# Graph and expert network, first linear stage: loop of one group, search read from PSUM, loads further ahead, expert rows zeroed in the second sum

## What was changed

- The loops of the first stage take one group in each iteration. `left` and `kept` have one half instead of two, `x` has four in place of two.
- x is loaded two groups ahead, in one DMA for 500 rows; the raw weights have two halves and are loaded one group ahead. The stores of x + h_self are one DMA a group, those of `kept` two.
- The products of the four tiles have a PSUM bank each, and the first round of the search reads them there, no longer from `h`.
- x is added to the product by TensorE (a matmul with the identity, 256 columns) and no longer by GpSimd; `xs` is stored out of `h`.
- The 32 writes of zeros to the expert rows move out of the first stage, to ScalarE's queue in `second_sum`: 7 ahead of its loop, one in each of the 25 iterations. A buffer of zeros for them is set there by VectorE.

```diff
-        x = sb("a_x", [SUB, 2, PER, D])
+        XRING = 4
+        x = sb("a_x", [SUB, XRING, PER, D])
...
-        raw = sb("a_raw", [128, KD, D])
+        raw = sb("a_raw", [128, 2, KD, D])
...
-        hp = [pb(f"a_hp{i}", [128, 512]) for i in range(2)]
+        hp = [pb(f"a_hp{j}", [128, 512]) for j in range(PER)]
...
-            with engine.Fori(m * HALF, (m + 1) * HALF - (1 if ends_here else 0)) as two:
-                body(two * 2 + 1, 1)
-                body(two * 2 + 2, 0)
+            start, end = max(first, 1 + m * E0), min(last, 1 + (m + 1) * E0)
+            with engine.Fori(start, end) as g:
+                body(g)
...
+                def load_x(g):
+
+                    apart(sp, x_in, (g - 1) * 16, S["started"])
+                    apart(sp, hp_done, (g - (XRING - 1)) * PER, S["started"])
+                    sp.dma_start(half(x, g), rows_of(A["x"], g)).then_inc(x_in, 16)
 
                 def load_raw(g, m):
+
+                    apart(sp, raw_in, (g - 1) * 16, S["started"])
                     apart(sp, rest_done, g, S["started"])
...
+                def store_xs(g):
+
+                    apart(sp, h_done, g * PER + 2 * PER, S["started"])
+                    apart(sp, xs_out, g * 16, S["started"])
+                    sp.dma_start(rows_of(M["xs"], g), half(h, g)[:, :, 0:D]).then_inc(xs_out, 16)
+
+                def store_kept(g, n):
+
+                    apart(sp, kept_out[n], g * 16, S["started"])
+                    apart(sp, kept_done, g * PER + (2 * n + 2), S["started"])
+                    sp.dma_start(rows_of(M["kept"], g, 2 * n, 2), kept[:, 2 * n:2 * n + 2, :]).then_inc(kept_out[n], 16)
+
+                def group(g, m, more=True):
                     if more:
-                        load_x(g + 1, 1 - n)
+                        load_x(g + 2)
+                    if m is not None:
+                        load_raw(g + 1, m)
+                    store_xs(g - 1)
+                    if not isinstance(g, int) or g > 1:
+                        store_kept(g - 2, 1)
                     zero_sums(g)
-                    zero_slots(g)
-                    for j in range(PER):
-                        store_kept(1 - n, g * PER + (j - PER), j)
+                    store_kept(g - 1, 0)
...
-                        for k in range(KD):
-                            last = nc.tensor.matmul(hp[j % 2][0:SUB, :], xT[:, j, k, :], w[:, k, :], start=k == 0, stop=k == KD - 1)
-                        last.then_inc(hp_done, 1)
+                        pe.wait_ge(left_done, g * OF_GROUP + (j // 2 * 2 * ROUNDS + j % 2 + 1))
+                        nc.tensor.matmul(hp[j][0:SUB, :], xT[:, j, 0, :], w[:, 0, :], start=True, stop=False)
+                        nc.tensor.matmul(hp[j][0:SUB, 0:D], T["ident"][0:SUB, 0:SUB], slot_of(x, g, j), start=False, stop=False)
+                        nc.tensor.matmul(hp[j][0:SUB, :], xT[:, j, 1, :], w[:, 1, :], start=False, stop=True).then_inc(hp_done, 1)
...
-                    nc.gpsimd.tensor_tensor(xs[:, j, :], x[:, n, j, :], h[:, n, j, 0:D], ALU.add).then_inc(x_free, 1)
...
+                def largest(g, pair, r):
+
+                    for i in range(2):
+                        j = 2 * pair + i
+                        if r == 0:
+                            apart(dve, h_done, g * PER + (j + 1 + PER), S["started"])
+                        else:
+                            apart(dve, left_done, replaced(g, j, r - 1), S["started"])
+                        nc.vector.max(top[:, j, :], left[:, j, :] if r else hp[j][0:SUB, D:2 * D]).then_inc(top_done, 1)
...
+                def group(g, more=True):
+                    largest(g - 1, 0, 0)
+                    norm(g)
+                    for r in range(1, ROUNDS):
+                        largest(g - 1, 0, r)
+                    for r in range(ROUNDS):
+                        largest(g - 1, 1, r)
+                    if more:
+                        statistics(g + 1)
...
+        zeros = sb("c_zeros", [128, 4 * (D + META)])
...
+                def zero_slots(n):
+                    rows = M["buf"][bass.ds(n * ZERO, ZERO) if not isinstance(n, int) else slice(n * ZERO, n * ZERO + ZERO), :]
+                    act.dma_start(rows.rearrange("(p j) c -> p (j c)", j=4), zeros[:, :]).then_inc(zeroed, 16)
+
+                act.wait_ge(zeros_set, 1)
+                for n in range(G, zero_chunks):
+                    zero_slots(n)
                 with act.Fori(0, G) as g:
+                    zero_slots(g)
```

More of the change, by code:

```diff
@@ L234, in first_linear @@
         tp = [pb(f"a_tp{i}", [128, 512]) for i in range(2)]
-        hp = [pb(f"a_hp{i}", [128, 512]) for i in range(2)]
-        x_in = [[sem(f"a_x_in{n}_{j}") for j in range(PER)] for n in range(2)]
+        hp = [pb(f"a_hp{j}", [128, 512]) for j in range(PER)]
+        x_first = [sem(f"a_x_first{j}") for j in range(PER)]
+        x_in = sem("a_x_in")
         consts_in = sem("a_consts_in")
         edges_in = sem("a_edges_in")
-        x_free = sem("a_x_free")
         stats_done = sem("a_stats_done")
@@ L254, in first_linear @@
         kept_done = sem("a_kept_done")
-        kept_out = [[sem(f"a_kept_out{n}_{j}") for j in range(PER)] for n in range(2)]
-        xs_out = [sem(f"a_xs_out{j}") for j in range(PER)]
+        kept_out = [sem(f"a_kept_out{n}") for n in range(PER // 2)]
+        xs_out = sem("a_xs_out")
         raw_in = sem("a_raw_in")
@@ L271, in first_linear @@
         ROUNDS = TOPK // 8
-        ZERO = 128 * 4
         PLANNED = 8
-        zero_chunks = E1 * P.slots // ZERO
-        assert zero_chunks * ZERO == E1 * P.slots and zero_chunks >= G
+        OF_GROUP = PER * ROUNDS
         def piece_of(matrix, e):
@@ L284, in expert_of, with rows_of, replaced, groups_of @@
             return nc.s_assert_within(g - (1 + m * E0), 0, E0 - 1, skip_runtime_bounds_check_because="the group is one of this matrix")
[L286 to L294, removed]
-            with engine.Fori(m * HALF, (m + 1) * HALF - (1 if ends_here else 0)) as two:
-                body(two * 2 + 1, 1)
-                body(two * 2 + 2, 0)
[L298 to L309, removed]
+        def rows_of(dram, g, first=0, count=PER):
+            at = g * GRP + first * SUB
+            return dram[slice(at, at + count * SUB) if isinstance(g, int) else bass.ds(at, count * SUB), :].rearrange("(j p) d -> p j d", p=SUB)
+        def replaced(g, j, r):
+            return g * OF_GROUP + (OF_GROUP + j // 2 * 2 * ROUNDS + 2 * r + j % 2 + 1)
+        def groups_of(engine, m, body, first=1, last=G):
+            start, end = max(first, 1 + m * E0), min(last, 1 + (m + 1) * E0)
+            with engine.Fori(start, end) as g:
+                body(g)
         with nc.Block() as block:
@@ L315, in _ @@
                 for j in range(PER):
-                    sp.dma_start(x[:, 0, j, :], x_t[j]).then_inc(x_in[0][j], 16)
+                    sp.dma_start(x[:, 0, j, :], A["x"][j * SUB:(j + 1) * SUB, :]).then_inc(x_first[j], 16)
                 sp.dma_start(w[:, :, :], A["w_first"].rearrange("(k p) n -> p k n", p=128)).then_inc(consts_in, 16)
+                sp.dma_start(x[:, 1, :, :], rows_of(A["x"], 1)).then_inc(x_in, 16)
                 sp.dma_start(dst_i[:, :], A["dst"]).then_inc(edges_in, 16)
-                for j in range(PER):
-                    sp.dma_start(x[:, 1, j, :], x_t[PER + j]).then_inc(x_in[1][j], 16)
                 sp.dma_start(T["src"][:, :], A["src"]).then_inc(edges_in, 16)
+                sp.wait_ge(x_in, 16)
+                sp.dma_start(x[:, 2, :, :], rows_of(A["x"], 2)).then_inc(x_in, 16)
                 sp.wait_ge(set_up, 4)
@@ L327, in zero_sums @@
                     sp.dma_start(rows.rearrange("(p j) c -> p (j c)", j=PER), zeros[0:SUB, 0:PER * (D + 1)]).then_inc(zeroed, 16)
[L329 to L336, removed]
@@ L344, in load_raw @@
                     apart(sp, rest_done, g, S["started"])
[L345 to L359, removed]
-                    if more:
-                        load_x(g + 1, 1 - n)
-                    zero_sums(g)
-                    zero_slots(g)
-                    for j in range(PER):
-                        store_kept(1 - n, g * PER + (j - PER), j)
-                sp.sem_inc(rest_done, 1)
-                for m in range(len(names)):
-                    each_group(sp, m, lambda g, n: group(g, n, m, True), lambda g, n: group(g, n, m, False))
+                    sp.dma_start(half(raw, g), A[f"L0_ffn_{names[m]}"][bass.ds(expert_of(g, m), 1), :, :].rearrange("e (k p) n -> p (e k) n", p=128)).then_inc(raw_in, 16)
@@ new lines, in group @@
+                def group(g, m, more=True):
+                    if more:
+                        load_x(g + 2)
[4 more added lines that the diff above has]
+                        store_kept(g - 2, 1)
+                    zero_sums(g)
+                    store_kept(g - 1, 0)
+                sp.sem_inc(rest_done, 2)
+                load_raw(1, 0)
+                group(1, 0)
@@ L370, in _ @@
```

(160 more changed lines are left out.)

31 lines of the change are left out of this document (9 added, 22 removed).

## What the kernel has to compute

```python
# first layer; feat = layernorm(x), n = 12500, 212500 edges
h_self  = feat @ W_self
h_neigh = feat @ W_neigh
h_sparse = keep the 32 largest of each row of h_neigh, zero elsewhere
summed = segment_sum(h_sparse[src], dst)
x = x + h_self + summed / max(deg, 1)
# second layer: dense layer of 8 experts, weights W1, W2, Wo (8 x 256 x 256 each)
# third layer: segment_sum(rows[src] * edge_weight, dst), linear, batch norm, relu
# fourth layer: 8 experts, each with a buffer that is zero where no row was sent
```

## Where the time went without the edit

| | before |
|---|---|
| median of 3 runs | 6993.98 us |
| the profiled execution: its time, its span | 6987.14 us, 6985.6 us |
| mean granted TensorE clock | 0.842 |
| busy share TensorE, VectorE, ScalarE, GpSimd | 74%, 49%, 29%, 62% |
| DMA | 794.08 MB, mean 114 GB/s |
| gathers of the second sum (line 1469), on GpSimd | 1664, 1579.1 us busy, 949 ns each; idle before them 661.6 us, of it 488.9 us "issue" |
| writes of zeros to the expert rows (line 331) | 32, 520 KB each |

### Profiler output for the unedited kernel

The page is one execution under the profiler, slowest core; times in us unless marked ns, Lnnn a source line. Parts: engine busy times, 40 slices in busy tenths (PEclk is TensorE's granted clock), DMA queues, the critical chain, the costliest instruction groups (busy, mean ns, idle before and its releaser), DMA issues. The chain is left out here.

```text
span 6985.6 us, 109847 instructions
## 1 busy us (share of the span) xinstructions
PE 5159.7 (74%) x24068; PEld 4059.7 (58%) x24069; DVE 3391.4 (49%) x9183; ACT 2051.0 (29%) x3664; POOL 4323.4 (62%) x4452
## 2 busy tenths in 40 slices
PE   5454799999898999989989555555555555446998
PEld 2122677777777777777777344444444444335998
DVE  6572455545455555455545233333233233686675
ACT  2220343444443444434445000000000000344665
POOL 4445666566665665656651677777777777564554
PEclk7776899999999999999999777777777777556999
DMA  4334344344343443433431444444444444563221
GB/s 135 124 133 118 93 103 108 98 101 109 99 106 98 101 109 100 106 101 100 108 98 50 130 137 136 137 137 137 137 139 137 133 139 137 155 168 109 78 65 40
DMA packets 456766, 794.08 MB, mean 114 GB/s; under 512 B 85501, under 2 KB 322495, under 8 KB 456556
## 3 DMA queue, kind: packets, MB, share of 16 engines
q0 software_dynamic: 212096, 505.03, 28.3%
q1 hardware_dynamic: 231835, 274.37, 12.4%
q10 hardware_dynamic: 12625, 12.80, 0.6%
HBM read 594.17 MB, written 199.97 MB: 114 GB/s over the span
## 5 line engine op out<-in xcount | busy, mean ns | idle before, releaser
L667 POOL DMA_INDIRECT b_rows<-kept_rows,b_index x1664 | 1729.0, 1039 | 1173.6 <-PE b_sum_ps L737 721.3
L1469 POOL DMA_INDIRECT c_rows<-rel_rows,c_index x1664 | 1579.1, 949 | 661.5 <-issue 488.9
L1494 PE MATMUL c_sum_ps<-c_rows,c_sel 128*128 128x256 f32 x3328 | 1195.7, 523 | 883.3 <-DMA c_rows<-rel_rows,c_index 710.2
L1494 PEld LDWEIGHTS c_sum_ps<-c_rows,c_sel 128*128 128x128 f32 x3328 | 832.0, 262 | 1241.2 <-issue 661.6
L737 PE MATMUL b_sum_ps<-b_rows,b_sel 128*128 128x257 f32 x3328 | 928.7, 426 | 285.9 <-DVE b_sel L784 147.1
L737 PEld LDWEIGHTS b_sum_ps<-b_rows,b_sel 128*128 128x128 f32 x3328 | 665.6, 209 | 515.7 <-DMA b_rows<-kept_rows,b_index 208.6
L1163 ACT ACTIVATE b_h_part<-b_h_ps,b_shift,b_g 128x500 fp32r<-128x500 f32 x800 | 613.9, 767 | 1099.9 <-PE b_h_ps L991 1099.9
L1307 DVE TENSOR_TENSOR b_h_part<-b_h_full,b_h_part 128x500 fp32r<-128x500 f32 x800 | 530.8, 678 | 421.3 <-ACT b_h_full L1163 416.4
L1535 DVE TENSOR_TENSOR c_win<-c_sum_ps,c_so_far 128x256 f32<-128x256 f32 x208 | 88.2, 424 | 1301.6 <-PE c_sum_ps L1494 1295.1
L1023 PE MATMUL b_y_ps<-first_of_Wo,b_h_part 128*128 128x256 f32 x3200 | 644.5, 294 | 21.4 <-DVE b_h_part L1307 17.8
L1299 DVE SCALAR_TENSOR_TENSOR b_acc<-b_y_ps,b_gate,b_acc 125x256 f32 (+1 forms) x800 | 349.4, 479 | 608.2 <-PE b_y_ps L1023 606.9
(11 more groups left out here) (247 smaller groups left out, 8070.2 us busy)
## 6 DMA issues: line engine op xcount, KB each, us to landing
sum<-b_win POOLq DMA_DIRECT2D x208, 128.5 KB
b_rows<-kept_rows,b_index POOLq DMA_INDIRECT x1664, 2.9
c_rows<-rel_rows,c_index POOLq DMA_INDIRECT x1664, 2.8
c_so_far<-sum SPq DMA_DIRECT2D x208, 128.0 KB, 2.3
sum<-c_win SPq DMA_DIRECT2D x208, 128.0 KB
expert_rows<-a_zeros SPq DMA_DIRECT2D x32, 520.0 KB
f_w<-in_L_ffn_w POOLq DMA_DIRECT2D x16, 1024.0 KB, 8.3
f_rows<-expert_rows SPq DMA_DIRECT2D x49, 260.0 KB
```

The costliest lines, as they stand in the source:

```text
L667: nc.gpsimd.indirect_dma_start(out=rows[:, j, 0:D], out_offset=None, in_=table, in_offset=bass.IndirectOffsetOnAxis(ap=index[:, parity, j: ...
L1469: nc.gpsimd.indirect_dma_start(out=rows[:, r, j, :], out_offset=None, in_=M["rel"], in_offset=bass.IndirectOffsetOnAxis(ap=index[:, r, j:j ...
L1494: nc.tensor.matmul(sum_ps[:, r % 2, 0:D], sel[:, r % 2, j, :], rows[:, r, j, :], start=j == 0, stop=j == CH - 1).then_inc(rows_used, 1)
```

## Measured

New time over old: 0.9923, so faster.

The changed kernel takes 6945.71 us, the median of 4 runs (6928.88 to 6952.0), against 6997.0 us of before (4 runs, 6992.69 to 7000.58). The ratio is 0.9923, with a 95% interval of 0.9903 to 0.9944: faster by 0.8%, some 51 us, where 154 us were forecast. The profiled execution has a span of 6949.9 us (before 6985.6), at a mean granted clock of 0.849.

What follows compares the result with a forecast made beforehand. VectorE was to set the first stage's pace, with DMAs and TensorE close, at 16 us a group: 6994 - 144 (groups) - 18 (drain) + 8 (second sum) = 6840 us, range 6780 to 6910.

Steps and rivals of the forecast that it cites:

- VectorE waits for x and for the loop's code: First stage: VectorE waits 127.9 us for x and up to 10.5 us at an iteration's start; the change shortens this.
- VectorE sets the pace, 16 us a group, 144 us saved: First stage: VectorE's 14.6 us, DMAs and TensorE lie close; a group falls from 22 to 16 us, saving 144 us.
- The drain loses 18 us: End of first stage: the drain of stores loses eight large writes, about 18 us saved.
- The second sum pays about 8 us for the 17 MB: Second sum: takes 17 MB of writes; GpSimd's issue of gathers bounds it, DMAs at 0.46; 8 us charged.
- The stages with the same code were taken as unchanged: Stages whose code is the same: the sum has no term for them.
- The strongest way to the other side: First stage: code fetched anew for 24 groups costs 190 us against 162 gained; near 7030 us; slower: chance 0.03.

## Looking back

### Why the prediction was wrong

The prediction was 6840 us, within 6780 to 6910; measured were 6946. The side (faster) was right, the size was not. The main cause of the measured outcome: the first stage became 113 us shorter (582.0 to 469.0 us), because its loop was rewritten and at the same time 17 MB of zeros left its DMAs; and 77 us of that were lost in two later stages, because the rewritten first stage, now of another length, moved their code. With instructions that never run put in, so that this code stood where it had stood, the kernel took 6886.7 us, ratio 0.9843 (0.9827 to 0.986) instead of 0.9923, with the dense stage back from 3327 to 3282 us and routing from 452 to 424 us. That time lies within the predicted range.

In the two traces the time fell by 36 us where 154 were forecast, so 118 us were missed (106 by the medians): 49 in the first stage and 69 behind it, which are the 77 us lost there less 8 us that had been charged to the second sum.

- **VectorE waits for x and for the loop's code; with the loads ahead and a body half as long these waits go.** The waits went: 127.9 to 9.4 us for x, and no stand at an iteration's start is left. Fetching of code as the cause of these stands fits the trace: three packets of the instruction queue fall into the one of 10.5 us before the change. But the loads ahead were not needed for the gain: with x and the raw weights as late as before, all else changed, the kernel took 6941.3 us, no slower. What let the loads go out in time is that SyncE no longer stands at the kept rows of a group before it issues them: it did so for 145.0 of 300 us before, for 9.2 after and for 8.9 with the late loads. No run changed that order alone, so its own share of the gain is not shown. With the zeros put back, all else changed, the first stage took 552 us, and with the zeros alone moved 563 us.
- **VectorE sets the pace, 16 us a group, 144 us saved.** This term of the sum was mis-sized. A group took some 17.7 us, and the loop saved some 95 us (113 less the 18 of the drain), with VectorE busy 354.5 of 450 us. The DMAs were taken at 160 GB/s, the rate of the best slices; over 300 us this loop moved 128 GB/s with the loads ahead, 129 with late loads and 128 with two tiles of kept rows. 2.3 MB at 130 GB/s are 17.7 us. With a quarter of x loaded, a sixth of the bytes less, the stage became 39 us shorter, so the bytes are a part of the pace. But 130 GB/s is no ceiling: with the zeros put back the same loop moved 136 GB/s. What else holds a group at that length is not shown. The Trainium skill says in "DMA: Bandwidth & Descriptors", section "Issuing engines are not separate DMA queues", that DMAs started by different engines run on the same 16 DMA engines and interleave. No run here shows it, since the zeros changed their queue and their stage together; put back, they cost the first stage 83 us.
- **The drain loses 18 us.** It did: from the start of GpSimd's last multiplication of kept rows to the next stage it took 26.2 us before and 8.0 after.
- **The second sum pays about 8 us for the 17 MB.** It paid nothing: 2106.1 and 2105.3 us. GpSimd's issue of gathers (1578 us busy, 489 us of idle that nothing else ended) leaves the DMAs room; they went from 136 to 144 GB/s there.
- **The stages with the same code were taken as unchanged.** This is the step that failed most: it cost 77 us, which the sum put at nothing. The prediction did see fetching of code as a cost and looked for it only in the loop that was rewritten. It did not ask where the rewritten part's length puts the loops behind it.
- **The strongest way to the other side, code fetched anew for each group at 10.5 us.** It did not come: the instruction queue has 5 packets in 300 us of the new loop, 23 in the same stretch before.

The Trainium skill bears on this in "Runtime: NRT & Kernel Launch", section "Instruction fetch mechanics": the sequencer fetches code by a DMA queue of its own, in blocks of 16 KiB into a small buffer, and a taken branch to code outside that buffer forces a fetch before execution goes on. The traces agree that instructions come by DMA queues beside the others, and the shorter loop has fewer packets (5 against 23 in 300 us). On the size they agree in one queue alone: the packets of the one named q8 have 16 KiB each (19 of them), while those that fall into the sums are of q14 and have 8 KB each (171 packets, 1.39 MB on the page of the profile).

What stays open is how a packet of 8 KB comes to delay the gathers by some half a microsecond. In the changed kernel the gather that was issued within 2 us ahead of the second step's sum landed after 6.5 us, against 6.1 before and 6.0 with moved code (medians of 23 groups). A packet inside a sum is not enough for a delay: one falls into the seventh step's sum too, in 22 of 23 groups, and that sum took 77.0 us in all before and 75.8 after. The stretch from there to the next sum is the second place where time went, 471.3 us before, 480.0 after and 471.7 with moved code over 22 groups, and it was not taken apart. So the runs show that the position of the code decides the time, and that the packets' places go with it; that the packets are the cause is argued. The runs don't tell a packet's own effect from a short stop of the engine that asked for it (GpSimd, which issues the gathers, among them), nor which engine's code it is, since all five were moved at once. The routing stage came back as well (424.2 us), but it varies by some 15 us among kernels with the new first stage (437 to 452), and nothing in it was taken apart.

### What to carry to other kernels

A limit that the sum calls "close to the others" is to be priced at the rate that it holds over a long stretch of the same stage (130 GB/s here), not at that of its best slices (160). A queue that issues in order is to be asked first what it stands at. Two cures may be worth little alone and much together: the zeros moved alone made the first stage 19 us shorter, the loop rewritten alone 30, both 113. For the whole kernel these are ratios of 0.9968, 1.0012 and 0.9923, since every kernel with the rewritten loop also has the loss in the later stages. And when a rewrite changes the length of code ahead of long loops, compare those loops stage by stage; if one is slower with the same work, move its code with instructions that never run before looking for a cause in the data.

### What the runs showed of the hardware

- Moving code without changing it changed the dense stage by 45 us of 3327 (1.4%) and the kernel by 59 us. The time goes with the position in all eight kernels: 3277, 3275 and 3282 us in the three with the old one, 3325 to 3336 us in the five with the other.
- Gathers of 128 rows landed after 2.9 us in the median of the dense stage before, 2.8 after. One that was issued just ahead of the second step's sum took longer, in one group 5.9 us before, 6.7 in the changed kernel and 6.0 with moved code. The last column is the time to landing, which the trace has for one of the two issues (in this order of kernels):

```profile
b_rows<-kept_rows,b_index POOLq DMA_INDIRECT x2, 5.9
...
b_rows<-kept_rows,b_index POOLq DMA_INDIRECT x2, 6.7
...
b_rows<-kept_rows,b_index POOLq DMA_INDIRECT x2, 6.0
```

- In the routing stage VectorE's small operations take turns in being slow. The multiplication of 125 x 4 numbers at line 1962 took 293 ns before and 2731 ns after, and the comparison at line 1954 took 2401 ns before and 314 after, with GpSimd's scatters beside them:

```profile
L1962 DVE TENSOR_SCALAR e_token<-e_token 125x4 f32<-125x4 f32 x25 | 68.3, 2731 | 0.9
...
L1954 DVE TENSOR_TENSOR e_chosen<-e_first,e_most 125x32 f32<-125x32 f32 x25 | 7.9, 314 | 0.9
```

With moved code the same two took 294 and 1663 ns. I read the long times as waits inside an instruction, since the same operation on as many numbers takes 293 ns elsewhere; what it waits for is not shown. A mean of such a line is no price of the operation.
